# A new static order of work on every engine and in the transfer queue, in a bidirectional state-space block with eight experts

**Profile.** One profiled execution on the slowest core, in us unless ns is written; L12 is line 12 of the kernel. 1 busy time (PEld: TensorE's weight loads), 2 busy tenths in 40 slices (PEclk: granted clock), 3 DMA queues, 4 the chain that ended last, 5 costly groups with the idle time before them and its releaser, 6 DMA issues.

```text
span 237.9 us, 2781 instructions; the slowest of 8 cores (233.5 to 237.9 us)
## 1 busy us (share of the span) xinstructions
PE 183.8 (77%) x782; PEld 87.8 (37%) x782; DVE 199.1 (84%) x275; ACT 170.1 (72%) x284; POOL 120.1 (50%) x52
## 2 busy tenths in 40 slices
PE   0797975458958969939776888357499978999994
PEld 0554332122423335305422442232134434455363
DVE  2583999949899999999999999999989999706351
ACT  2137896997797979999999989539372355769631
POOL 0000000699965679775656687666539955530000
PEclk9999997587988979995697569758679999999999
DMA  5950049933996750199599139507920410043001
GB/s 95 258 134 0 35 100 210 206 64 77 175 216 133 153 105 32 14 213 212 105 236 228 32 74 202 116 2 137 205 45 3 107 24 1 4 89 75 0 3 32
DMA packets 18953, 24.69 MB, mean 104 GB/s; under 512 B 2446, under 2 KB 18298, under 8 KB 18938
## 3 DMA queue, kind: packets, MB, share of 16 engines
q1 hardware_dynamic: 18794, 24.48, 49.7%
q10 hardware_dynamic: 144, 0.03, 0.1%
HBM read 22.36 MB, written 2.15 MB: 103 GB/s over the span
## 4 chain that ended last, share of the span: by engine, by line
DVE 31%; PE 31%; issue 24%; ACT 6%; DMA 5%; SPq 1%; DVEq 0%
PE ps_job L536 19%; DVE states L1029 18%; DVE ps_b L1015 9%; PE ps_b L536 6%; PE ps_du L536 6%; DMA drep<-delta_scratch 3%; ACT dec L850 3%; DMA w_average<-in_average 2%; ACT L723 2%; DVE yz L1040 1%; DVE x_or_prod L941 1%; DVE un L910 1%; SPq L477 1%; ACT xs L729 0%; DVE ps_b L983 0%
## 5 line engine op out<-in xcount | busy, mean ns | idle before, releaser
L1097 POOL TENSOR_TENSOR states<-states,bcrep 128x1500 f32<-128x1500 f32 (+1 forms) x32 | 106.1, 3321 | 77.3 <-DMA bcrep<-bc_scratch 40.5
L1029 DVE TENSOR_TENSOR_SCAN states<-dec,ps_b 128x750 f32<-128x750 f32 x64 | 106.6, 1696 | 1.1 <-PE ps_job L536 1.1
L850 ACT ACTIVATE dec<-drep,decay 128x374 f32<-128x374 f32 x112 | 57.3, 594 | 8.7 <-DVE states L1029 6.4
L1015 DVE TENSOR_TENSOR ps_b<-ps_du,bcrep 128x750 f32<-128x750 f32 x64 | 57.1, 931 | 3.5 <-DMA bcrep<-bc_scratch 3.0
L723 ACT ACT_TABLE_LOAD x39 | 50.0, 1283 | 1.4 <-PEq L1116 0.7
L536 PE MATMUL ps_du<-du,w_sel_d 128*128 128x375 f32 x64 | 33.8, 628 | 8.8 <-DVE ps_b L1015 8.8
L536 PE MATMUL ps_job<-eun,w_w 128*128 128x375 f32 x52 | 23.4, 562 | 4.6 <-issue 4.0
L536 PEld LDWEIGHTS ps_du<-du,w_sel_d 128*128 128x128 f32 x64 | 14.0, 236 | 24.3 <-issue 20.7
L729 ACT ACTIVATE hidden<-ps_job,w_cols 128x375 f32<-128x375 f32 x26 | 14.4, 572 | 11.5 <-PE ps_job L536 11.3
L536 PE MATMUL ps_job<-states,w_sum_n 128*32 128x375 f32 x256 | 21.9, 481 | 0.2 <-POOL states L1097 0.2
L536 PE MATMUL ps_job<-un,w_conv_rep 128*128 128x375 f32 x32 | 13.0, 540 | 5.3 <-issue 2.7
(11 more groups left out here) (136 smaller groups left out, 214.0 us busy)
## 6 DMA issues: line engine op xcount, KB each, us to landing
bcrep<-bc_scratch SPq DMA_DIRECT2D x28, 375.0 KB, 8.1
drep<-delta_scratch SPq DMA_DIRECT2D x28, 187.5 KB, 6.0
spread_w<-bc_scratch SPq DMA_DIRECT2D x6, 375.0 KB, 6.0
delta_scratch<-delta SPq DMA_DIRECT2D x7, 187.5 KB, 3.6
x_or_prod<-in_x SPq DMA_DIRECT2D x2, 375.0 KB, 6.5
bcrep<-bc_scratch SPq DMA_DIRECT2D x4, 187.5 KB, 6.7
w_w<-in_w SPq DMA_DIRECT2D x1, 512.0 KB, 5.4
bc_scratch<-bc SPq DMA_DIRECT2D x8, 46.9 KB, 3.7
```

Of the source, the lines that this page charges most:

```text
L850: ins = act.activation(dec[:, step % DEC_SLOTS, k * T + 1:k * T + T], drep[:, n % 2, g, seg(r)], ACT.Exp, scale=decay[:, 1, at:at + 1])
L1015: v.tensor_tensor(ps_b[:, part].rearrange("p (a b) -> p a b", b=T), ps_du[:, step % 2, 0:T].unsqueeze(1).to_broadcast([P, NG // 2, T]), bc ...
L1029: v.tensor_tensor_scan(states[:, step % ST_SLOTS].rearrange(flat)[:, part][:, order], dec[:, step % DEC_SLOTS, r + i * half:r + i * half + ...
L1097: g.tensor_tensor(states[:, step % ST_SLOTS, part], states[:, step % ST_SLOTS, part], bcrep[:, n % 2, 1, part], ALU.mult)\
```

**Timings so far.**

| | us |
|---|---|
| median of 3 runs | 241.2 (240.28 to 250.32) |
| the profiled execution: its own time | 239.68 |
| its span, slowest core (core 7) | 237.9 |
| spans of the 8 cores | 233.5 to 237.9 |
| VectorE busy | 199.1 (84%) |
| TensorE busy | 183.8 (77%) |
| ScalarE busy | 170.1 (72%) |
| GpSimd busy | 120.1 (50%) |
| first step's first multiplication begins | 28.71 |
| last scan begins | 202.21 |

**Computes.**

```python
h = depthwise_conv5_stride2(x, tok_w) + tok_b        # 32 clips, 750 x 64 -> 375 x 64, f32
h = prelu((h - clip_mean) * rsqrt(clip_var + 1e-3) * gamma + beta)
u = layernorm(h)
def mamba(u):                                        # run forward, and on reversed time
    x, z = split(u @ in_w.T)                         # 128 channels each
    x = silu(causal_depthwise_conv4(x) + conv_b)
    dt, B, C = split(x @ xproj_w.T)                  # 16, 16, 16
    delta = softplus(dt @ dt_w.T + dt_b)
    for t:  s = exp(delta[t] * A) * s + delta[t] * x[t] * B[t]    # 128 x 16 states
            y[t] = sum_n s * C[t]
    return ((y + x * D) * silu(z)) @ out_w.T
h = h + (mamba(u) + reverse(mamba(reverse(u)))) / 2
e = layernorm(h)
w = the two largest of softmax(e @ gate_w + gate_b), others 0      # 8 experts
out = h + sum_k w[k] * (gelu(e @ W1[k] + b1[k]) @ W2[k] + b2[k])
```

**Modification.** Only the tables are laid out anew; every job and every transfer is still done once, except that 12 `warm` matmuls remain of 15 (two wide ones of three). ScalarE ahead of the first step: `gvar 0` stands ahead of `conv 1`, `cen 1` ahead of `wdt`, `bc 0` ahead of `spread 0`, and `x 2` and `x 3` come before the first decays made from `drep`. TensorE: `bc 0` stands behind `dt 0`, ahead of three `brep` jobs and `spread 0`. VectorE: `un 0` stands ahead of `mean 1`, `un 1` in step 1 between the multiplications. `load w2` comes later in the transfer queue, and writes to scratch are grouped ahead of reads. At the end ScalarE takes `out 3` and `evar 3` right after `trans 2`, where two hidden layers of expert work stood between. The job lists of the middle steps are shuffled by a few steps in both directions. The core of the diff:

```diff
 BEFORE = {
-    'pe': [('warm', 271), ('warm', 247), ('warm', 89), ('warm', 102), ('warm', 197), ('warm', 250), ('mean', 0),
-        ('warm', 129), ('warm', 117), ('gvar', 0), ('warm', 115), ('warm', 224), ('wdt',), ('warm', 59), ('cen', 0),
-        ('warm', 131), ('warm', 93), ('warm', 125), ('var', 0), ('mean', 1), ('warm', 281), ('gvar', 1), ('x', 0),
-        ('x', 1), ('brep', 0), ('dt', 1), ('dt', 0), ('brep', 1), ('brep', 3)],
-    'act': [('conv', 0), ('conv', 1), ('gvar', 0), ('wdt',), ('cen', 0), ('var', 0), ('gvar', 1), ('x', 0), ('x', 1),
-        ('dt', 1), ('dt', 0), ('spread', 0), ('bc', 0), ('cen', 1), ('spread', 3), ('spread', 1), ('var', 1),
-        ('spread', 2)],
+    'pe': [('warm', 317), ('warm', 343), ('warm', 351), ('warm', 333), ('warm', 316), ('warm', 129), ('mean', 0),
+        ('warm', 329), ('gvar', 0), ('warm', 346), ('warm', 349), ('warm', 323), ('warm', 353), ('cen', 0),
+        ('var', 0), ('cen', 1), ('mean', 1), ('warm', 331), ('wdt',)],
+    'act': [('conv', 0), ('gvar', 0), ('conv', 1), ('cen', 0), ('var', 0), ('cen', 1), ('wdt',), ('gvar', 1),
+        ('x', 0), ('x', 1), ('dt', 1), ('dt', 0), ('bc', 0), ('spread', 0), ('var', 1), ('spread', 2), ('spread', 1),
+        ('spread', 3), ('x', 2), ('x', 3)],
     'pool': [],
-    'dve': [('conv', 0), ('mean', 0), ('conv_w', 0), ('prelu', 0), ('conv', 1), ('conv_w', 1), ('mean', 1), ('un', 0),
-        ('brep', 0), ('prelu', 1), ('brep', 1), ('du', 0), ('brep', 3), ('du', 1), ('brep', 2)],
+    'dve': [('conv', 0), ('conv_w', 0), ('conv_w', 1), ('mean', 0), ('prelu', 0), ('conv', 1), ('un', 0), ('mean', 1),
+        ('prelu', 1), ('brep', 0), ('du', 0), ('brep', 1), ('brep', 3), ('du', 1), ('brep', 2)],
 }
 BESIDE = {
     'pe': {
-        0: [('brep', 2), ('spread', 0), ('du', 0), ('cen', 1), ('bc', 0), ('spread', 3), ('spread', 1), ('var', 1),
-            ('du', 1)],
-        1: [('spread', 2), ('x', 2)],
-        4: [('dt', 2), ('x', 3), ('z', 2), ('cen', 3), ('bc', 1), ('cen', 2), ('z', 0), ('dt', 3), ('var', 2)],
-        5: [('sum', 0), ('var', 3)],
-        6: [('z', 1)],
-        7: [('z', 5), ('z', 6)],
-        8: [('x', 5)],
-        9: [('sum', 1), ('x', 7)],
-        10: [('z', 4), ('x', 4), ('dt', 4), ('x', 6), ('wo',), ('dt', 5)],
...
-        31: [('exp', 1, 1), ('exp', 1, 0), ('exp', 1, 3), ('hid', 2, 1), ('hid', 2, 6), ('hid', 2, 3), ('logit', 2),
-            ('hid', 2, 2), ('late',), ('hid', 2, 4), ('exp', 1, 2), ('sum', 7), ('trans', 2), ('hid', 2, 0),
-            ('hid', 2, 5), ('out', 3), ('hid', 2, 7), ('evar', 3), ('base', 1), ('exp', 2, 2), ('exp', 2, 1),
-            ('logit', 3), ('hid', 3, 1), ('hid', 3, 4), ('exp', 2, 0), ('hid', 3, 2), ('hid', 3, 3), ('hid', 3, 5),
...
+        0: [('gvar', 1), ('x', 0), ('x', 1), ('brep', 0), ('dt', 1), ('dt', 0), ('bc', 0), ('brep', 1), ('brep', 3),
+            ('brep', 2), ('spread', 0), ('du', 0), ('spread', 2), ('var', 1), ('du', 1), ('spread', 1)],
+        1: [('spread', 3), ('x', 3), ('x', 2)],
+        3: [('bc', 1)],
+        4: [('dt', 2), ('cen', 2), ('dt', 3), ('z', 1)],
+        5: [('z', 0), ('cen', 3), ('z', 2), ('var', 2)],
+        6: [('sum', 0), ('var', 3)],
+        8: [('x', 5), ('z', 6), ('z', 3), ('z', 4), ('x', 6)],
+        9: [('wo',), ('x', 4), ('sum', 1), ('bc', 2), ('dt', 4), ('out', 0), ('dt', 5)],
+        10: [('dt', 6)],
...
+        23: [('logit', 1), ('trans', 0), ('hid', 0, 4), ('hid', 0, 1), ('exp', 0, 1)],
...
+            ('logit', 2)],
+        31: [('hid', 2, 2), ('hid', 2, 4), ('late',), ('exp', 1, 2), ('sum', 7), ('trans', 2), ('out', 3),
+            ('hid', 2, 5), ('evar', 3), ('base', 1), ('hid', 2, 3), ('hid', 2, 7), ('logit', 3), ('hid', 3, 2),
+            ('hid', 3, 0), ('hid', 3, 4), ('exp', 2, 1), ('exp', 2, 0), ('exp', 2, 2), ('trans', 3), ('hid', 3, 1),
+            ('exp', 2, 3), ('hid', 3, 5), ('spr', 3, 0), ('spr', 3, 2), ('hid', 3, 3), ('spr', 3, 1), ('exp', 3, 0),
+            ('base', 2), ('exp', 3, 2), ('exp', 3, 1), ('hid', 3, 6), ('hid', 3, 7), ('spr', 3, 3), ('exp', 3, 3),
             ('base', 3)],
     },
     'act': {
-        1: [('x', 2)],
-        3: [('dt', 2), ('x', 3), ('z', 2), ('cen', 3), ('bc', 1), ('cen', 2), ('z', 0), ('dt', 3), ('var', 2),
...
-        23: [('trans', 0), ('z', 7)],
-        28: [('exps', 1), ('hid', 1, 4), ('hid', 1, 7), ('hid', 1, 3), ('hid', 1, 1), ('trans', 1), ('out', 2),
-            ('hid', 1, 5)],
-        29: [('result', 0), ('hid', 1, 2), ('hid', 1, 0)],
-        30: [('hid', 1, 6), ('evar', 2), ('hid', 2, 1), ('hid', 2, 6), ('hid', 2, 3), ('hid', 2, 2), ('exps', 2),
-            ('hid', 2, 4), ('trans', 2), ('hid', 2, 5), ('hid', 2, 0)],
-        31: [('out', 3), ('evar', 3), ('hid', 2, 7), ('result', 1), ('exps', 3), ('hid', 3, 1), ('hid', 3, 2),
-            ('hid', 3, 4), ('hid', 3, 3), ('trans', 3), ('hid', 3, 0), ('hid', 3, 5), ('spr', 3, 0), ('spr', 3, 1),
-            ('hid', 3, 6), ('spr', 3, 2), ('hid', 3, 7), ('result', 2), ('spr', 3, 3), ('result', 3)],
+        20: [('exps', 0), ('evar', 1), ('hid', 0, 7), ('trans', 0), ('hid', 0, 3), ('hid', 0, 4), ('hid', 0, 1)],
...
+        29: [('evar', 2), ('hid', 1, 6), ('result', 0), ('hid', 2, 6), ('hid', 2, 1), ('hid', 2, 0), ('hid', 2, 2)],
+        30: [('hid', 2, 4), ('exps', 2), ('trans', 2), ('out', 3), ('evar', 3)],
+        31: [('hid', 2, 7), ('result', 1), ('hid', 2, 5), ('hid', 2, 3), ('exps', 3), ('hid', 3, 2), ('hid', 3, 0),
+            ('hid', 3, 4), ('trans', 3), ('hid', 3, 5), ('hid', 3, 1), ('spr', 3, 0), ('spr', 3, 1), ('hid', 3, 3),
...
     'pool': {
-        0: [('skip', 0), ('skip', 1)],
-        3: [('du', 2)],
...
+        2: [('du', 2)],
+        3: [('skip', 0), ('skip', 1)],
...
     'dve': {
-        (1, 2): [('un', 1)],
-        (6, 3): [('un', 2), ('gate', 0), ('un', 3)],
+        (1, 0): [('un', 1)],
+        (6, 0): [('un', 2)],
+        (6, 1): [('gate', 0)],
+        (7, 3): [('un', 3)],
...
+        (29, 3): [('eun', 2)],
-        (30, 3): [('eun', 2), ('prod', 1, 1), ('prod', 1, 0)],
...
 DMAS = [('load', 'w1'), ('write delta', 1), ('write bc', 1), ('write bc', 0), ('read delta', 1), ('read bc', 0),
-    ('read bc', 1), ('load', 'w2'), ('write delta', 2), ('write bc', 2), ('read delta', 2), ('write delta', 3),
-    ('read bc', 2), ('write bc', 3), ('read delta', 3), ('read bc', 3), ('write delta', 4), ('write bc', 4),
-    ('read delta', 4), ('read bc', 4), ('write bc', 7), ('write delta', 5), ('write bc', 5), ('read delta', 5),
-    ('write bc', 6), ('write delta', 6), ('read bc', 5), ('write delta', 7), ('read delta', 6), ('read bc', 6),
-    ('read delta', 7), ('write w', 0), ('read w', 0), ('read bc', 7), ('write w', 1), ('read w', 1), ('write w', 2),
+    ('read bc', 1), ('write delta', 2), ('write bc', 2), ('write delta', 3), ('write bc', 3), ('read delta', 2),
+    ('read bc', 2), ('load', 'w2'), ('read delta', 3), ('read bc', 3), ('write bc', 4), ('write delta', 4),
+    ('write delta', 5), ('write delta', 6), ('read delta', 4), ('write bc', 5), ('read bc', 4), ('read delta', 5),
+    ('read bc', 5), ('write bc', 7), ('write delta', 7), ('read delta', 6), ('write bc', 6), ('read delta', 7),
+    ('read bc', 6), ('write w', 0), ('read w', 0), ('read bc', 7), ('write w', 1), ('read w', 1), ('write w', 2),
     ('read w', 2)]
```

More of the change, by code:

```diff
@@ L91 @@
[L91 to L105, removed]
-        31: [('exp', 1, 1), ('exp', 1, 0), ('exp', 1, 3), ('hid', 2, 1), ('hid', 2, 6), ('hid', 2, 3), ('logit', 2),
-            ('hid', 2, 2), ('late',), ('hid', 2, 4), ('exp', 1, 2), ('sum', 7), ('trans', 2), ('hid', 2, 0),
-            ('hid', 2, 5), ('out', 3), ('hid', 2, 7), ('evar', 3), ('base', 1), ('exp', 2, 2), ('exp', 2, 1),
-            ('logit', 3), ('hid', 3, 1), ('hid', 3, 4), ('exp', 2, 0), ('hid', 3, 2), ('hid', 3, 3), ('hid', 3, 5),
-            ('exp', 2, 3), ('trans', 3), ('hid', 3, 0), ('exp', 3, 1), ('spr', 3, 0), ('exp', 3, 0), ('spr', 3, 1),
-            ('base', 2), ('hid', 3, 6), ('spr', 3, 2), ('exp', 3, 2), ('hid', 3, 7), ('spr', 3, 3), ('exp', 3, 3),
+        0: [('gvar', 1), ('x', 0), ('x', 1), ('brep', 0), ('dt', 1), ('dt', 0), ('bc', 0), ('brep', 1), ('brep', 3),
+            ('brep', 2), ('spread', 0), ('du', 0), ('spread', 2), ('var', 1), ('du', 1), ('spread', 1)],
@@ new lines @@
+        1: [('spread', 3), ('x', 3), ('x', 2)],
[6 more added lines that the diff above has]
+        10: [('dt', 6)],
+        11: [('z', 5), ('x', 7)],
+        12: [('evar', 0)],
+        13: [('sum', 2)],
+        14: [('hid', 0, 6), ('dt', 7), ('logit', 0), ('bc', 3)],
@@ new lines @@
+        15: [('hid', 0, 0), ('hid', 0, 2)],
+        16: [('hid', 0, 5)],
+        17: [('sum', 3)],
+        20: [('z', 7), ('out', 1), ('evar', 1), ('sum', 4)],
+        21: [('hid', 0, 7), ('hid', 0, 3)],
+        23: [('logit', 1), ('trans', 0), ('hid', 0, 4), ('hid', 0, 1), ('exp', 0, 1)],
+        25: [('exp', 0, 0), ('sum', 5), ('exp', 0, 2), ('hid', 1, 0)],
+        26: [('exp', 0, 3)],
```

(94 more changed lines are left out.)

**After the run.** Run time went up by 1.1%.

| | before | after |
|---|---|---|
| median | 240.28 us (7 runs, 239.36 to 250.32) | 242.09 us (7 runs, 241.32 to 242.74) |
| ratio after to before | | 1.011, 95% interval 1.0071 to 1.0149 |
| profiled execution: its own time | 239.68 us | 242.60 us |
| its span, slowest core | 237.9 us (core 7) | 240.8 us (core 4) |
| spans of the 8 cores | 233.5 to 237.9 us | 235.7 to 240.8 us |

The last two lines are worked out from the spans of all 8 cores in every execution (7 of the kernel after; 8 to 15 of the kernel before, in the sessions of the experiments). Executions in which one die ran slower at a lower clock, or which took over 1.5% more than the fastest of the same kernel, as the one of 250.32 us, are left out of the ratios and of these means.

The account below looks back on a forecast made before the run. VectorE was taken to set the pace to about 202 us, with TensorE nearly full behind the last scan. 241.2 - 3.0 - 1.1 + 1.1 - 0.5 = 237.7, put at 238.0 us for some tenths given back; range 234.5 to 242.0.

Parts of the forecast that it names:

- The wait of 3.04 us for the transfer of B and C goes, since `bc 0` comes earlier: VectorE, unit 1, between 27 and 72 us: the chain begins some 3 us earlier, the wait vanishes, -3.0 us.
- The wait of 1.11 us for the sum of unit 0 goes with it, since GpSimd starts earlier: VectorE, between 27 and 72 us: GpSimd starts weighting earlier, so the sum's wait goes too, -1.1 us.
- `bc 0` and `cen 1` delay the first step by 1.1 us: Start: `bc 0` ahead of three `brep` jobs costs 0.8, `cen 1` before `x 0` on ScalarE perhaps 0.3, +1.1 us.
- The middle steps have the same VectorE work and no idle time, so nothing is counted: Middle steps: same VectorE work and no idle time worth naming, so no change counted.
- The end gains 0.5 us: End: table load and two hidden layers leave the way of `evar 3`; TensorE full there, so only -0.5 us.
- The strongest way to the other side: the reshuffled middle makes ScalarE late for a few steps, 244 us: Middle: ScalarE or the transfer queue late, two waits like 3.04 us give 244 us; slower by over 2%: 0.09.

Follow-up runs that it names:

- step 21 mended alone: Kernel after with exps 0 at the head of ScalarE's list 19 and gate 4 at the end of step 22; ratio to before 1.0064.
- the repair of step 6: Kernel after with z 0, cen 3, sum 0 ahead of z 2, skip ahead of du 2, un 2 and gate 0 later; alone ratio 1.0128.

**Why the prediction was wrong.**

The forecast was 238.0 us, 1.3% under the 241.2 us known then; measured were 242.09 us against 240.28, slower by 1.1%, just outside the range (234.5 to 242.0). Times such as +33.7 below are us after the first scan of the same core, and "comes at" is where the scan of a step begins.

**The main cause.** VectorE sets the pace, and the new order gives jobs of ScalarE and TensorE too little lead, so that VectorE waits for them in the middle. Seven of 8 cores lose 2.1 to 2.3 us in step 6, for `un 2`, and two lose 1.0 and 0.7 to 1.0 us more in step 21, for `exps 0` and `gate 4`. The wait of step 6 was followed back: `x 2` and `x 3` were put ahead of the decays on ScalarE, which then stands still 1.71 us for TensorE, granted 0.66 of its clock in that stretch (core 0, 35 to 40 us), with 16 decays of 8.07 us behind it. With these two jobs alone moved behind the first decays, step 6 came at +30.8 to +31.2 us on all cores, where the seven with the wait had +33.4 to +33.7. The mean core took 236.5 us with this move alone, 236.6 us with step 21 mended alone and 235.7 us with both, of 237.3 us (before: 235.1 to 235.4), so these two account for most of what the mean core lost. For the kernel's time, which is that of the slowest core, it is less clear: the ratio was 1.0114 with the move alone, 1.0064 with step 21 alone and 1.0053 (1.0017 to 1.0088) with both, of 1.011 (1.0071 to 1.0149), and these intervals overlap. The Trainium skill, in "TensorE: Matmul & The Clock Gate", section "What's actually happening", says that the array's clock is gated according to how busy the engine has been, with full and half rate as the two states; the rows agree on the two rates: on core 0 of the new order the two matmuls of one `ps_du` take 0.79 us at 29.65 us, where the granted clock is 1.00, and 1.59 us at 45.76 us, where it is 0.50.

**The slowest core.** The metric takes the slowest of 8, and there a third loss shows: on core 4 of the profiled execution TensorE ran at 0.50 from 18 to 26 us, in the start, and the first step began at 33.35 us instead of 28.65 as on core 0. With both waits mended three of 8 cores had such a fall, and they were the three slowest (238.8 to 240.2 us, the rest at 234.8 to 236.4). What TensorE did before it fell is the same on all six cores that had it, of 56 profiled with this start: it stood still 1.09 us for VectorE's `h` ahead of `cen 0` and then 0.68 us for ScalarE's `sq` ahead of `var 0`, on core 4 at 14.7 and 16.3 us:

```profile
14.72 0.85 PE L539 MATMUL ps_job<-h,w_twin 128*64 128x377 f32 x4 [1.09 <-DVE h L909]
16.26 1.13 PE L539 MATMUL ps_job<-sq,w_average 128*128 128x377 f32 x2 [0.68 <-ACT sq L763]
```

Of the 56 cores 24 had both gaps and 32 had not the first; none of the 32 fell. Whether the change brought the fall is open. It has 12 unread matmuls in the start instead of 15, and the three that stood between `cen 0` and `var 0` are gone; with four added, these three among them, the gap of 0.68 us was gone, and none of 16 cores in two profiles showed a fall, though nine had the 1.09 us. Six of 24 against none of nine is too few to tell. Before, two of 8 cores had a shorter one, around 20 to 23 us, and their VectorE waited 5.3 and 5.4 us for the first `brep` instead of 3.7; with the old lists up to step 6 put back, five of 8 had it. The two waits mended and the matmuls added were not tried together without the repair of step 6 that only moved its wait.

Step by step:

- *The wait of 3.04 us for the transfer of B and C goes, since `bc 0` comes earlier.* It went, on every core. But it had been read from the slowest core of the kernel before; the other seven had 0 to 0.8 us of it. The term held for one core in eight. Together with the next one it is 4.1 of the 4.6 us of gains in the sum, so this step failed too.
- *The wait of 1.11 us for the sum of unit 0 goes with it, since GpSimd starts earlier.* Wrong. GpSimd did start earlier (38.55 us instead of 40.40 on core 0), but it finished the weighting of unit 0 later (56.7 us instead of 54.9), for `du 2`, now in its list of step 2 ahead of the fourth group, waits 3.81 us for ScalarE's `delta` (2.4 to 4.9 us on the 8 cores). And the sum ended at 63.5 us instead of 59.9, for TensorE had other jobs ahead of it, `z 2` and `var 2`, which waited for ScalarE. The 1.11 us, too, were of core 7 alone; the others had 0.5 us at most.
- *`bc 0` and `cen 1` delay the first step by 1.1 us.* Close in the sum, 0.7 us on core 0 (27.93 to 28.65) and on the median core, but not by its parts: it gave `bc 0` 0.8 us and `cen 1` 0.3. From ScalarE's first `xs` to the first multiplication, where `bc 0` stands, it is 7.2 us instead of 6.9, while from `un 0` to that `xs` it is 3.5 us instead of 2.3: ScalarE's table load for `x 0` waits for `gvar 1`, which TensorE now makes behind `wdt`. `un 0` itself began 0.8 us earlier on core 0.
- *The middle steps have the same VectorE work and no idle time, so nothing is counted.* This is the step that failed. That an engine has no idle time says that all others are early enough in this order; it says nothing of another order. The loss of this stretch was 1.6 us on the median core (first scan to step 31, 166.7 to 168.3 us).
- *The end gains 0.5 us.* Right: 35.4 us from the last scan's start on the median core, of 36.1 (0.2 us on core 7, from which it was read). The table load taken off the way of `evar 3` is 1.28 us long in the rows. The Trainium skill, "ScalarE activation tables: per-element evaluation and per-set limits", section "What a function is on this engine", has 1283 ns for it, and the trace agrees with 1.28. ScalarE lost six of its 39 loads and 8.3 us of busy time in all, and nothing more of that is seen in the time.
- *The strongest way to the other side: the reshuffled middle makes ScalarE late for a few steps, 244 us.* This was what happened, at about half the size (1.8 us slower, not 3.7); the waits came at steps 6 and 21, though, and not at `trans 0`, where it was looked for.

The row of `du 2` on GpSimd, core 0 of the new order:

```profile
52.35 0.98 POOL L1092 TENSOR_TENSOR du<-delta,xs 128x375 f32<-128x375 f32 x1 [3.81 <-ACT delta L732]
```

Moving `un 2` alone to its old place gave nothing (1.013): the wait reappeared 3.06 us long on the next VectorE job. Mending the lists of steps 3 to 6 took the wait from step 6 and brought one of 4.34 us in step 10 (1.0128). Both moved a wait and removed none. With `x 2` and `x 3` behind the first decays step 10 came earlier too (+52.7 instead of +54.3 on the median core), and even then part of the time returned in steps 8, 10 and 21.

**What to carry to other kernels.**

In a static order the wait that the profile names is the first job to meet a late chain. Follow it back to the engine that stood still with a long run of work behind it, here ScalarE 1.71 us ahead of 16 decays, before moving the job that waits. When an order is laid out anew, the thing to check is each side job's lead over the pacing engine at the slowest clock that TensorE shows in the trace, since an engine without idle time is full only in the present order. And where the metric is the slowest of 8 cores, read a wait on all cores before counting it.

**What the runs showed that had not been expected.**

TensorE's clock in one and the same stretch of one program differs from core to core: with the four matmuls added it is 0.66 on cores 0 and 3 and 1.00 on cores 1, 5 and 6 between 35 and 40 us. So cores fall into groups, with step 6 coming 30.8, some 31.9 or 33.7 us after the first scan. Where the clock was 1.00 there and neither step 6 nor step 21 waited, cores of the new order took 232.6 to 232.8 us, where the fastest core of the profiled execution before needed 233.5. That is not shown to be a gain: over all executions cores of the kernel before came down to 232.1 us.
